# Scores two chunks ahead in quarter buffers, and a normalize moved before a residual add

## The edit

In a head, the scores of chunk i+2 are issued before the sums of chunk i, where it was i+1, and the first two chunks' scores are issued at the start. Chunks of at most 512 columns take one 512-column quarter of the score region and one quarter of the strips; wider ones take two. In the residual stage `norm_attn(qk + 1)` is issued before the residual add of tile qk, where it was behind it.

```diff
+    stQ = [Buf((stripA if i < 2 else stripB).ap[:, (i % 2) * (_sw // 2):
+                                                 (i % 2 + 1) * (_sw // 2)])
+           for i in range(4)]
...
+    sSq = [Buf(R01[:, i * 512:(i + 1) * 512]) for i in range(4)]
...
+            for c in chunks:
+                cols = p.n_c[c] * 128
+                if quarter_pool:
+                    ns = 1 if cols <= 512 else 2
+                    if ns == 2 and ptr % 2 == 1:
+                        ptr += 1
+                    base = ptr % 4
+                    ptr += ns
+                    sbufs = sSq[base:base + ns]
+                    s_ap = R01[:, base * 512:base * 512 + cols]
+                    st_src = stripA if base < 2 else stripB
+                    st0 = (base % 2) * 512
+                    tbufs = stQ[base:base + ns]
+                    t_ap = st_src.ap[:, st0:st0 + cols]
...
             emit_S(0)
+            if len(chunks) > 1:
+                emit_S(1)
             for ci, c in enumerate(chunks):
...
-                if ci + 1 < len(chunks):
-                    emit_S(ci + 1)
...
+                if ci + 2 < len(chunks):
+                    emit_S(ci + 2)
                 if ci % 2 == 0:
                     emit_abs(1, which="dve")
...
             for qk in range(n):
                 xt, mv, rstd = xrot[qk % 3]
+                if qk + 1 < n:
+                    norm_attn(qk + 1)
+
                 @sec("vector")
                 def _(v, w, qk=qk, xt=xt):
                     xt.rd(w)
...
-                if qk + 1 < n:
-                    norm_attn(qk + 1)
                 if qk + 2 < n:
                     st_attn(qk + 2)
                     ld(qk + 2)
```

More of the change, by code:

```diff
@@ L310, in build_program @@
     qmA, qmB = stripA, stripB
+    _sw = max(p.QT * 128, p.D // 2)
+    stQ = [Buf((stripA if i < 2 else stripB).ap[:, (i % 2) * (_sw // 2):
+                                                 (i % 2 + 1) * (_sw // 2)])
+           for i in range(4)]
+    for i, sq in enumerate(stQ):
+        link_pair(sq, stripA if i < 2 else stripB)
     silu_t = sb("silu_t", (128, p.TQ), BF16)
@@ L372, in build_program @@
             o.others = o.others + [hb]
+    sSq = [Buf(R01[:, i * 512:(i + 1) * 512]) for i in range(4)]
+    for i, sq in enumerate(sSq):
+        over = [psSA if i < 2 else psSB, downA] + ([psTr] if i == 0 else [])
+        over += [qkv8[i]]
+        for o in over:
+            link_pair(sq, o)
     qkv_rr = [0]
@@ L825, in emit_group @@
                 emit_head(gi, hh)
+        quarter_pool = p.TQ >= 512
         def emit_head(gi, hh):
@@ L829, in emit_head, with _ @@
             chunks = [c for c in range(p.TT) if p.n_c[c] > 0]
+            alloc = []
+            ptr = 0
+            for c in chunks:
[12 more added lines that the diff above has]
+                    t_ap = st_src.ap[:, st0:st0 + cols]
+                else:
+                    base = ptr % 2
+                    ptr += 1
+                    sbufs = [psSA if base == 0 else psSB]
+                    s_ap = R01[:, base * 1024:base * 1024 + cols]
+                    tb = stripA if base == 0 else stripB
+                    tbufs = [tb]
+                    t_ap = tb.ap[:, 0:cols]
+                alloc.append((cols, sbufs, s_ap, tbufs, t_ap))
             def emit_S(ci):
                 c = chunks[ci]
-                cols = p.n_c[c] * 128
-                sreg = psSA if ci % 2 == 0 else psSB
+                cols, sbufs, s_ap, _, _ = alloc[ci]
                 @sec("tensor")
-                def _(t, w, c=c, cols=cols, sreg=sreg):
+                def _(t, w, c=c, cols=cols, sbufs=sbufs, s_ap=s_ap):
                     Kg.rd(w)
                     Qb.rd(w)
-                    sreg.wr(w)
+                    for b in sbufs:
+                        b.wr(w)
                     ins = None
@@ L844, in _ @@
                         ins = t.matmul(
-                            sreg.ap[:, qb * 512:qb * 512 + wdt],
+                            s_ap[:, qb * 512:qb * 512 + wdt],
                             Kg.ap[:, hh * p.T + c * 128:hh * p.T + (c + 1) * 128],
@@ L849, in _ @@
                     tk = eP.inc(ins)
-                    sreg.note_write(tk)
+                    for b in sbufs:
+                        b.note_write(tk)
                     Kg.note_read(tk)
@@ L854, in emit_head, with _ @@
             emit_S(0)
+            if len(chunks) > 1:
+                emit_S(1)
             for ci, c in enumerate(chunks):
-                cols = p.n_c[c] * 128
-                sreg = psSA if ci % 2 == 0 else psSB
-                strip = stripA if ci % 2 == 0 else stripB
+                cols, sbufs, s_ap, tbufs, t_ap = alloc[ci]
                 @sec("vector")
-                def _(v, w, c=c, cols=cols, sreg=sreg):
-                    sreg.rd(w)
+                def _(v, w, c=c, cols=cols, sbufs=sbufs, s_ap=s_ap):
+                    for b in sbufs:
+                        b.rd(w)
                     masks_b.rd(w)
-                    tk = eV.inc(v.tensor_tensor(sreg.ap[:, cols - 128:cols],
-                                                sreg.ap[:, cols - 128:cols],
+                    tk = eV.inc(v.tensor_tensor(s_ap[:, cols - 128:cols],
+                                                s_ap[:, cols - 128:cols],
                                                 masks_b.ap[:, c * 128:(c + 1) * 128],
                                                 ALU.mult))
-                    sreg.note_write(tk)
+                    sbufs[-1].note_write(tk)
                     masks_b.note_read(tk)
                 @sec("scalar")
[L872 to L878, removed]
-                if ci + 1 < len(chunks):
-                    emit_S(ci + 1)
+                def _(s, w, cols=cols, sbufs=sbufs, s_ap=s_ap, tbufs=tbufs,
+                      t_ap=t_ap):
+                    for b in sbufs:
+                        b.rd(w)
+                    for b in tbufs:
+                        b.wr(w)
+                    tk = eA.inc(s.activation(t_ap, s_ap[:, 0:cols], AF.Exp))
+                    for b in sbufs:
+                        b.note_read(tk)
+                    for b in tbufs:
+                        b.note_write(tk)
+                if ci + 2 < len(chunks):
+                    emit_S(ci + 2)
                 if ci % 2 == 0:
@@ L885, in _ @@
                 @sec("tensor")
-                def _(t, w, ci=ci, c=c, cols=cols, strip=strip):
-                    strip.rd(w)
+                def _(t, w, ci=ci, c=c, cols=cols, tbufs=tbufs, t_ap=t_ap):
+                    for b in tbufs:
+                        b.rd(w)
                     ones128.rd(w)
@@ L898, in _ @@
                                        ones128.ap[:, :],
-                                       strip.ap[:, qb * 512:qb * 512 + wdt],
+                                       t_ap[:, qb * 512:qb * 512 + wdt],
                                        start=first, stop=False,
@@ L912, in _ @@
                     psOH.note_write(tpv)
-                    strip.note_read(tpv)
+                    for b in tbufs:
+                        b.note_read(tpv)
                     ones128.note_read(tden)
```

## What the kernel has to compute

```python
scores = jnp.einsum('bthd,bshd->bhts', q, k)
mask = jnp.tril(jnp.ones((T, T), dtype=scores.dtype))
scores = scores * mask
attn = jax.nn.softmax(scores / T ** 0.5, axis=-1)
out = jnp.einsum('bhts,bshd->bthd', attn, v).reshape(B, T, H * Dh)
...
def ternary_quant(w):
    scale = jnp.mean(jnp.abs(w)) + EPS
    q = jnp.clip(jnp.round(w / scale), -1.0, 1.0) * scale
...
hidden = jax.nn.silu(up) * gate
...
x = x + _layernorm(_L0_attn_ref(_layernorm(x), Wq, Wk, Wv, Wo))
x = x + _layernorm(_L0_ffn_ref(_layernorm(x), W_up, W_gate, W_down))
```

## The kernel as it stood

| | |
|---|---|
| times of two runs | 3369.43 and 3587.76 us |
| profiled execution, its own time | 3375.68 us |
| its span, slowest core | 3374.1 us |
| the other seven cores | 3331.5 to 3365.5 us |
| PE, DVE, ACT, POOL busy | 2591.6, 1407.0, 1129.8, 314.0 us |
| mean granted clock, slowest core | 0.868 |
| 445 to 1425 us (K, V and heads): PE, DVE, ACT busy | 716.9, 467.5, 242.6 us |
| the same stretch: granted clock, DMA | 0.82, 179 GB/s |
| 1765 to 1850 us (end of the residual stage, start of the FFN): PE, DVE, ACT busy | 28.2, 30.3, 45.0 us |

### Profiler output for the unedited kernel

How to read it: one execution, slowest core, us unless ns; L and a number is a source line. 1 busy time by engine, 2 the same in 40 slices (tenths; PEclk the granted TensorE clock), 3 DMA queues, 4 the chain that set the end, 5 groups by cost and what they waited for, 6 DMA issues and landing times.

```text
span 3374.1 us, 37076 instructions; the slowest of 8 cores (3331.5 to 3374.1 us)
## 1 busy us (share of the span) xinstructions
PE 2591.6 (77%) x12132; PEld 1259.2 (37%) x12132; DVE 1407.0 (42%) x1820; ACT 1129.8 (33%) x1269; POOL 314.0 (9%) x593
## 2 busy tenths in 40 slices
PE   3467768678678678586623999999999999999980
PEld 2333335245245254232212444444444444444430
DVE  3321153543543534631053535353545444444424
ACT  5543221321312312200035616253534435352502
POOL 1001111011010110001101101010101001010100
PEclk9769879788788788759956999999999999999875
DMA  4469854654745754512335726263544545362505
GB/s 136 130 195 246 212 176 136 231 149 140 256 129 157 229 147 162 175 26 42 44 114 168 215 66 206 88 195 105 172 128 147 153 130 170 105 192 87 184 0 162
DMA packets 136954, 498.18 MB, mean 148 GB/s; under 512 B 15728, under 2 KB 40304, under 8 KB 112192
## 3 DMA queue, kind: packets, MB, share of 16 engines
q1 hardware_dynamic: 54176, 297.89, 26.6%
q0 software_dynamic: 82592, 197.93, 23.6%
HBM read 512.46 MB, written 16.84 MB: 157 GB/s over the span
## 4 chain that ended last, share of the span: by engine, by line
PE 46%; DMA 19%; DVE 16%; issue 10%; ACT 8%; DVEq 0%; POOL 0%; ACTq 0%; POOLq 0%; SPq 0%
PE R L1535 46%; DMA arena_x<-GateL 8%; DVE arena_d L1535 4%; DVE absP L1535 3%; DVE arena_b L1535 3%; ACT qmC L1535 3%; DMA hbufB<-WoR 2%; DVE stats L1535 2%; DMA wqkB<-WqL 2%; DVE stripB L1535 2%; ACT arena_d L1535 2%; ACT stripA L1535 2%; DMA arena_x<-xs 2%; DMA arena_x<-xq 1%; DMA arena_x<-x_spill 1%
## 5 line engine op out<-in xcount | busy, mean ns | idle before, releaser
L1535 PE MATMUL R<-arena_c,arena_d 128*128 128x512 bf16 (+3 forms) x4480 | 1041.4, 387 | 61.1 <-DVE arena_d L1535 29.5
L1535 PEld LDWEIGHTS R<-arena_c,arena_d 128*128 128x128 bf16 x4480 | 445.3, 100 | 629.2 <-issue 176.8
L1535 PE MATMUL R<-arena_b,arena_d 128*128 128x512 bf16 x2048 | 461.6, 390 | 16.9 <-DVE arena_d L1535 16.9
L1535 ACT ACTIVATE arena_d<-arena_x,s_up 128x1024 bf16<-128x1024 f32 x128 | 146.4, 1144 | 607.5 <-DVE arena_d L1535 579.1
L1535 DVE TENSOR_REDUCE absP<-arena_x 128x1 f32<-128x2048 f32 x128 | 292.1, 2282 | 114.9 <-DMA arena_x<-UpL 61.3
L1535 PEld LDWEIGHTS R<-arena_b,arena_d 128*128 128x128 bf16 x2048 | 204.1, 100 | 274.3 <-issue 67.4
L1535 DVE CAST arena_d<-R 128x256 bf16<-128x256 f32 (+1 forms) x192 | 98.6, 514 | 373.7 <-PE R L1535 373.7
L1535 PE MATMUL R<-stripB,ones 128*128 128x512 bf16 x192 | 65.5, 400 | 229.2 <-ACT stripB L1535 229.1
L1535 PE MATMUL R<-arena_d,arena_a 128*128 128x256 bf16 x2048 | 226.3, 274 | 13.2 <-DMA arena_d<-WvR 13.2
L1535 DVE TENSOR_TENSOR down_acc<-down_acc,R 128x2048 f32<-128x2048 f32 x56 | 128.1, 2287 | 244.3 <-PE R L1535 244.3
L1535 DVE TENSOR_TENSOR arena_d<-arena_d,qmC 128x1024 bf16<-128x1024 bf16 x128 | 88.7, 693 | 314.7 <-ACT qmC L1535 314.7
(11 more groups left out here) (158 smaller groups left out, 2735.2 us busy)
## 6 DMA issues: line engine op xcount, KB each, us to landing
arena_x<-DownR SPq DMA_DIRECT2D x64, 1024.0 KB, 6.8
arena_x<-UpL SPq DMA_DIRECT2D x64, 1024.0 KB, 5.8
arena_x<-GateL SPq DMA_DIRECT2D x64, 1024.0 KB, 5.5
arena_x<-UpL SPq DMA_DIRECT2D x128, 512.0 KB, 4.9
arena_x<-GateL POOLq DMA_DIRECT2D x128, 512.0 KB, 4.8
arena_x<-DownR POOLq DMA_DIRECT2D x128, 512.0 KB, 6.0
arena_d<-WvR POOLq DMA_DIRECT2D x128, 64.0 KB, 4.4
arena_x<-xs SPq DMA_DIRECT2D x11, 512.0 KB, 4.0
```

The costliest lines, as they stand in the source:

```text
L1535: ins = getattr(eng, m)(*a, **k)
```

## Expected

The prediction took heads to be bound by alternating weight loads and VectorE reductions, not score matmuls. From 3369.4 us it took 27 us for the heads' starts and 2 for the residual stage, giving 3340 us, range 3300 to 3372.

## Timing with the edit

Change in run time: -0.34%.

The changed kernel is faster by a third of a per cent: the ratio of its time to that of the kernel before is 0.9966, 95% interval 0.995 to 0.9982. The median of 35 runs is 3362.11 us, and that of 34 runs of the kernel before 3380.88 us; by the ratio the gain is 0.0034 x 3381 = 11.5 us. (The two medians themselves lie 18.8 us apart, but they rest on all runs, whose spread is wide; the ratio is the better measure.) The forecast was 29 us.

The account below looks back on a forecast made before the run.

Parts of the forecast that it names:

- what bounds the heads: Heads: 1 MB loads (4.69 to 5.93 us) alternate with 2.30 us reductions over two buffers; at least 30 us of about 34.
- the mechanism at a second head's start: Head's start: scores issued first remove mask 2's 2.83 us stall; the reduction starts 2.2 us earlier, 1.7 us counted as kept.
- the multiplication by 16: Heads' starts: the 1.7 us kept at one head's start was counted for all 16 heads, 27 us in total.
- computing the normalize before the residual add: Residual stage, eight times: the new order gains 0 to 8 us, with 2 us counted in the sum.
- its chain goes through the store: Residual stage: the chain of waits goes through the store of 5.80 us, not through the add.
- earlier reductions make every load collide: Heads, strongest way to slower: loads of eight cores lengthen by 0.5 us, 16 x 4 links add 32 us, giving 3372 us.
- quarters make the gain: Heads' short chunks: the prediction said freer PSUM quarters gain little; a later run's rival said they carry the gain.

## Looking back

### Why the prediction was right about the direction and wrong about the size

**The main cause of the outcome.** Issuing the scores two chunks ahead took some 20 us of waits for scores off VectorE in every pair of kernels (50.2 to 29.8 us on the mean of the cores). How much of it stayed depends on the kind of head. As means of the cores over two profiles of the old order in the heads and two of the new, in the second heads of the eight groups the waits for scores fell by 13.7 us (31.7 to 18.0), the reductions between the masks waited 3.0 us longer for their weight loads (49.0 to 52.1), and the eight heads became 10.5 us shorter, 1.3 each. In the first heads the waits for scores fell by only 7.6 us (18.0 to 10.3), the waits for loads grew by 9.2 (70.1 to 79.3), and nothing was gained. With the 128 loads left out of both kernels the same edit shortened the heads by 23.6 us, the first ones as much as the second; with these loads halved in both it was 10.5 us in second heads and 2.5 in first. The kernel gained 11.5 us (ratio 0.9966). The order of the scores carries it alone: with it, and neither quarters nor the residual order, the ratio was 0.9955 (0.9933 to 0.9977).

The measured 3362.11 us lies inside the stated range of 3300 to 3372 us. That says little, as the range also held the time before from which it started, 3369.4 us.

**Right: what bounds the heads.** The prediction read the head as a cycle of a 1 MB load and a 2.3 us reduction over two buffers, not as TensorE work. With the loads halved the kernel before took 0.9793 of its time, and with none 0.959; with the changed kernel's reductions halved the ratio was 0.984 against 0.9966. Each shortens a link of that cycle.

The Trainium skill (DMA: Bandwidth & Descriptors, the section Anatomy of one DMA) splits a transfer on GpSimd's path into about 2.0 us fixed and bytes over 436 GB/s. A fixed part shows in these traces too: half the bytes took 1.44 us off a load of 5.49 us, not half. These loads go by SyncE's queue. If the form holds for them, the fixed part comes to 5.49 - 2 x 1.44 = 2.6 us and the rate to 524288 bytes in 1.44 us, 364 GB/s. That is an estimate: two sizes cannot test the form, and the rows were halved with the bytes.

**Right: the mechanism at a second head's start.** The scores of chunk 2 (chunks count from 0) were to go ahead of the sums of chunk 0 and bring the next reduction 2.2 us earlier. It came 5.76 us after a second head's first mask before and 3.72 us after the change, on the mean of cores and groups, 2.04 us earlier. Of this the prediction kept 1.7. Two profiled kernels have the old order in the heads (the kernel before, and it with the new residual order) and two the new one (the changed kernel, and it without quarters and residual order). From the mean of the first two to that of the others the eight second heads went from 281.0 to 270.5 us, 1.3 us each. Part of the loss is not the DMA's: without loads it was still 1.4 us, since the mask of chunk 4 then waits for its scores (1.70 us in one trace). The other part is that the reload issued earlier took 5.62 us where it had taken 5.23.

**Wrong: the multiplication by 16.** The step that failed is "16 heads x 1.7 = 27 us", the term of the sum for the stalls at the heads' starts. It took the rows of one group's second head for all heads; in place of 27 us the runs show 10.5 us in the second heads and about nothing in the first. The eight first heads gained nothing that shows: 285.9 and 292.0 us in the two profiles of the old order, 289.7 in both of the new one, where 8 x 1.7 = 13.6 us had been counted. Two things differ there. TensorE comes from the V projection at a granted clock of 1.00 (2.4 GHz), not 0.50 (1.2 GHz). The same six matmuls took 1.42 us there and 2.62 us at a second head's start, and the stall was short, 0.67 us in one trace against 2.83: the second reduction started 3.57 us into the head before and 2.84 after, only 0.7 us earlier. The window view of the kernel before shows both heads' starts (us in the stretch, then busy us of PE, PEld, DVE, ACT, POOL, the clock, DMA share, GB/s; the share counts in full the packets that start in the stretch, so it can pass 1):

```profile
839.00:843.00 4.00, 1.77 (x9) 0.56 (x8) 3.30 (x5) 2.21 (x3) 4.00 (x9) 1.00 1.17 117
874.80:878.80 4.00, 1.73 (x5) 0.53 (x5) 2.63 (x4) 3.04 (x4) 0.51 (x1) 0.50 0.30 110
```

And the DMA is full: GpSimd fetches the next group's V weights, whose last piece landed 14.2 us into the head. In the kernel before the reload after the second reduction took 7.56 us and landed 13.48 us into the head; in the changed kernel it was issued 0.7 us earlier, took 8.47 us and landed at 13.66. The two other profiles have 8.40 us and 14.32 for the old order and 8.51 us and 13.66 for the new. So of 0.7 us in the issue 0.24 us were left at the landing on the mean, which is less than the two old profiles differ. The other buffer's reload, issued 2.6 us into the head, was not moved by the edit at all. With the 128 loads left out the first heads gained 12.1 us in sum, 1.5 each, which shows that the gain was there and that the loads took it. (TensorE's granted clock over the first heads rose too with the loads gone, from 0.74 to 0.87 in the kernel before, so that pair does not differ in the loads alone.) That it is the V weights that slow those reloads is read from the DMA view (66.7% of the engines' time at a first head's start, 0.2% at a second's) and from the pieces themselves, which took 2.86 us instead of 4.75 once the loads were gone; no run moved them, so this link is argued, not shown.

**Wrong, and small: the residual order.** 2 us were counted for computing the normalize before the residual add. Alone it measured 1.001 (0.998 to 1.004), which is too wide for 2 us; but the stage took 148.7 and 150.1 us with the new order and 148.6 and 147.4 with the old. The reading that its chain goes through the store was right, and should have given 0.

**The sum again.** 29 us forecast, less 8 x 1.7 for the first heads, less 8 x 0.4 for the second, less 2 for the residual stage, leaves 10 us, against 11.5 measured.

**Ruled out.** That earlier reductions make every load collide and cost more than is won (0.5 us a load, four loads a head in series): the one reload that moved did lengthen by 0.4 to 0.5 us, but the loads issued in second heads took 5.52 and 5.48 us on the mean against 5.48 and 5.49 (in first heads 6.50 and 6.51 against 6.22 and 6.47), and the heads' sum did not grow in either new kernel against the mean of the two old ones. That quarters make the gain: without them it was all there.

### What to carry to other kernels

Before a stall's price is multiplied by the number of iterations, look at one iteration of every kind: here heads alternate, with another clock and another DMA load at the start of each kind, and only one kind had the full stall. If the engine freed from a stall next waits for a DMA, ask whether that load really starts earlier, and whether the DMA is idle then; if it is full, the wait only changes its name. A quick test of what an edit is worth by itself is both kernels with the suspected bound taken out, with an eye on what else moves then, as the clock did here.

### What the runs showed of the hardware that was not expected

- Halving a 1 MB load of 128 rows of 8 KB to rows of 4 KB shortened it from 5.49 to 4.05 us only.
- 64 KB pieces with short rows (2228 packets for 1.02 MB on the software queue, with 283 for 2.07 MB on the other) held 66.7% of the DMA engines' time against 39.3%. Such a piece took 4.75 us to land beside the 1 MB loads, and 2.86 us without them.
- Heads and projections trade a little. Without loads the changed kernel's heads were 23.6 us shorter, but the seven stretches of K and V projection between groups grew from 416.7 to 422.2 us on the mean of the cores. The window view of the first 4 us of one such stretch, before and then after, has TensorE at a granted clock of 0.79 and of 0.50; on the mean of cores and groups it is 0.73 and 0.52. TensorE's granted clock over the second head just before was 0.80 and 0.75.

```profile
857.00:861.00 4.00, 4.00 (x16) 1.68 (x15) 0.40 (x1) 3.37 (x4) 0.49 (x1) 0.79 0.61 228
```

```profile
844.00:848.00 4.00, 4.00 (x11) 1.36 (x9) 0.49 (x1) 3.91 (x5) 0.49 (x1) 0.50 0.50 198
```

With the loads in place the projections did not grow (420.7 before, 418.3 after). What sets the moment at which the clock rises was not tried, so that the clock makes the whole difference is not shown.
